# Causal attention in one megakernel: q and k projected once per batch and copied by DMA into packed tiles, with the next batch's projections placed among the attention steps

### What does this kernel compute?

```python
def _L3_attn_ref(x, W_attn, W_proj):          # x: (4, 1024, 128) here, after a layer norm
    N_HEAD = 4
    hs = C // N_HEAD                          # 32
    qkv = x @ W_attn
    q, k, v = jnp.split(qkv, 3, axis=2)       # each to (B, N_HEAD, T, hs)
    ...
    att = jnp.einsum('bhqd,bhkd->bhqk', q, k) * scale
    att = jnp.where(causal, att, jnp.finfo(att.dtype).min)
    att = jax.nn.softmax(att, axis=-1)
    y = jnp.einsum('bhqk,bhkd->bhqd', att, v)
    y = y.transpose(0, 2, 1, 3).reshape(B, T, C)
    return y @ W_proj
```

### Which lines change?

The q and k projections are no longer repeated by weights. Each is projected once per batch (w_qk has 256 columns instead of 1024) in pieces of 512 tokens, so a batch has 6 pieces instead of 18 units. Each q or k piece is split into a high and a low tile, kept in y, and 64 DMAs a batch, each of 32 partitions x 2 KB (32 for each half of the tokens), copy them from there into the heads' packed tiles. The pieces of the next batch are placed among this batch's steps, at steps 12, 16, 20, 24, 28 and 32, and their evictions one step later. The copies for the next batch start when this batch's last scores have been made. Step 0 waits for the first half's copies, step 16 for the second half's. The transposes of v move to step 2. To free a PSUM bank for the pieces, the output and the turned inverse have one bank each instead of two alternating places, and the inverse is turned earlier. The last batch is a second copy of the step program, without pieces. The last layer's weights are staged in pieces of 512 columns instead of 2048, behind the first batch's copies in SyncE's order. In the last layer, tiles that borrowed w_qk's space get their own.

```diff
-    k.w_qk = Split(k, "w_qk", [P, 2, HEADS, P], ctx)
+    k.w_qk = Split(k, "w_qk", [P, 2, P], ctx)
...
-        w_hi = [flat2(part)[:, i * T:i * T + T] for part in (k.w_qk.hi, k.w_qk.lo) for i in range(RING // 2)]
+        w_hi = [sb(f"weighted_hi{i}", [P, T], F32R)[:] for i in range(RING)]
...
-    UNITS = 18
+    PIECES, WIDE = 6, 512
...
-        qk = [[sb(f"f_{n}{h}", [P, N], F32R) for h in range(HEADS)] for n in "qk"]
...
+        qk = [sb(f"f_{n}", [P, HEADS, N], F32R) for n in "qk"]
+        parts_of = [[k.y[:, (2 * w + low) * N:(2 * w + low + 1) * N].bitcast(F32R) for low in range(2)] for w in range(2)]
...
-        weights = Splitting(k, "f_weights", k.split_last, [k.y[:, i * E * H3:(i + 1) * E * H3] for i in range(2)])
-        of_x, of_hi = sb("f_of_x", [P, 2]), sb("f_of_hi", [P, 2])
...
+        weights = Splitting(k, "f_weights", k.split_last, [sb(f"f_stage{i}", [P, 512]) for i in range(2)])
...
-        OUT, INV = [ps[:, 6 + i, 0:P] for i in range(2)], [ps[:, 6 + i, P:2 * P] for i in range(2)]
+        OUT, INV = ps[:, 6, 0:P], ps[:, 7, 0:P]
...
-        LATE_INV, LATE = 2, 3
+        TAKE_INV, TAKE_OUT = LAG + HEADS + 1, LAG + HEADS + 4
...
-        units = [(2, 0, 0), (2, 0, 1)] + [(w, h, half) for half in range(2) for w in range(2) for h in range(HEADS)]
-        unit_banks = (0, 1, 2, 3, 6, 7)
-        unit_bank = lambda u: ps[:, unit_banks[u % len(unit_banks)]]
-        last_unit = lambda bank: max(u for u in range(UNITS) if unit_banks[u % len(unit_banks)] == bank)
-        TURN_V = 6
-        cols = lambda half: slice(half * 512, half * 512 + 512)
...
+        pieces = [(0, 0), (1, 0), (0, 1), (1, 1), (2, 0), (2, 1)]
+
+        piece_at = lambda n: (n - 12) // 4 if n >= 12 and n % 4 == 0 and (n - 12) // 4 < PIECES else None
+        early_area = lambda p: ps[:, (0, 1, 2, 3, 6, 7)[p]]
+        area = lambda p: ps[:, 7]
+        some_of = lambda i: slice(i * WIDE, i * WIDE + WIDE)
+        LOADS = 16 * 4 * 2 * HEADS
...
             def _(sp):
+                def pack(b):
+                    for half, packed in enumerate((packed0, packed1)):
+                        sp.wait_ge(proj_taken, b * PIECES + 2 * half + 2)
+                        tokens = slice(half * 512, half * 512 + 512)
+                        for h in range(HEADS):
+                            for w in range(2):
+                                for r in range(4):
+                                    part = parts_of[w][r // 2 if w else r % 2]
+                                    sp.dma_start(qk[w][32 * r:32 * r + 32, h, tokens].bitcast(F32),
+                                                 part[32 * h:32 * h + 32, tokens].bitcast(F32)).then_inc(packed, 16)
+
+                pack(0)
                 weights.load(sp)
+                with sp.Fori(1, B) as b:
+                    sp.wait_ge(s_ready, b * STEPS)
+                    pack(b)
...
-                g = nc.gpsimd
-                for r in range(4):
-                    rows = slice(32 * r, 32 * r + 32)
-                    for w, (low, scale) in enumerate(((r % 2, SCALE), (r // 2, 1.0))):
-                        g.memset(of_x[rows, w:w + 1], low * scale).then_inc(consts, 1)
-                        g.memset(of_hi[rows, w:w + 1], (1 - 2 * low) * scale).then_inc(consts, 1)
-
-                pool.wait_ge(consts, 16)
-                weights.split_loaded(pool, g)
+                weights.split_loaded(pool, nc.gpsimd)
...
-                with pe.Fori(0, B) as b:
-                    for u, (w, h, half) in enumerate(units):
-                        if u == TURN_V:
-                            pe.wait_ge(proj_taken, b * UNITS + 2)
-                            pe.wait_ge(added, b * 2 + 1)
-                            for kb in range(QT):
-                                mm = t.transpose(TR[:, kb], vT[:, kb * P:kb * P + P], k.ident[:])
-                            mm.then_inc(v_ready, 1)
-                        if u >= len(unit_banks):
-                            pe.wait_ge(proj_taken, b * UNITS + u - len(unit_banks) + 1)
-                        x = [part[:, bass.ds(b * N + half * 512, 512)] for part in (xT.hi, xT.lo)]
-                        left = (k.w_v.hi[:], k.w_v.lo[:]) if w == 2 else (k.w_qk.hi[:, w, h], k.w_qk.lo[:, w, h])
-                        product(t, unit_bank(u), left, x).then_inc(proj_ready, 1)
...
+                def project(b, p, into):
+                    w, i = pieces[p]
+                    x = [part[:, bass.ds(b * N + i * WIDE, WIDE)] for part in (xT.hi, xT.lo)]
+                    left = (k.w_v.hi[:], k.w_v.lo[:]) if w == 2 else (k.w_qk.hi[:, w], k.w_qk.lo[:, w])
+                    product(t, into, left, x).then_inc(proj_ready, 1)
+
+                def batch(b, last):
+                    def turn_v():
+                        pe.wait_ge(proj_taken, b * PIECES + PIECES)
+                        pe.wait_ge(added, b * 2 + 1)
+                        for kb in range(QT):
+                            mm = t.transpose(TR[:, kb], vT[:, kb * P:kb * P + P], k.ident[:])
+                        mm.then_inc(v_ready, 1)
...
-                        if n < 4:
-
-                            pe.wait_ge(proj_taken, b * UNITS + last_unit(n) + 1)
-                        elif n == 4:
-                            pe.wait_ge(proj_taken, b * UNITS + UNITS)
+                        if n == 0:
+                            pe.wait_ge(packed0, b * LOADS + LOADS)
+                        elif n == NARROW:
+                            pe.wait_ge(packed1, b * LOADS + LOADS)
...
-                            t.matmul(into, qk[0][h][:, qi * P:qi * P + P], qk[1][h][:, some],
+                            t.matmul(into, qk[0][:, h, qi * P:qi * P + P], qk[1][:, h, some],
...
-                        if qi >= 2:
-                            pe.wait_ge(y_taken, b * QT + qi - 1)
+                        if qi:
+                            pe.wait_ge(y_taken, b * QT + qi)
...
-                                mm = t.matmul(OUT[qi % 2][rows], val[:, kb, rows], turnedT(n)[:, place(n, kb)],
+                                mm = t.matmul(OUT[rows], val[:, kb, rows], turnedT(n)[:, place(n, kb)],
...
-                        t.transpose(INV[qi % 2], inv_wide[:, qi % 2].rearrange("p h d -> p (h d)"), k.ident[:]).then_inc(i_ready, 1)
+                        if qi:
+                            pe.wait_ge(i_taken, b * QT + qi)
+                            if not last:
+                                pe.wait_ge(proj_taken, (b + 1) * PIECES + min(max(qi - 1, 0), PIECES))
+                        t.transpose(INV, inv_wide[:, qi % 2].rearrange("p h d -> p (h d)"), k.ident[:]).then_inc(i_ready, 1)
 
                     for n in range(STEPS + OUT_LAG):
+                        if n == LAG:
+                            turn_v()
                         if n < STEPS:
                             scores(n)
                         if 0 <= n - LAG < STEPS:
...
-                            if i == 3:
+                            if i == 0:
                                 turn_inv(qi)
+                        if piece_at(n) is not None and not last:
+
+                            pe.wait_ge(i_taken, b * QT + (n - OUT_LAG) // 4 + 1)
+                            project(b + 1, piece_at(n), area(piece_at(n)))
...
+                for p in range(PIECES):
+                    project(0, p, early_area(p))
+                pe.wait_ge(proj_taken, PIECES)
+                with pe.Fori(0, B - 1) as b:
+                    batch(b, False)
+                batch(B - 1, True)
...
-                with dve.Fori(0, B) as b:
-                    for u, (w, h, half) in enumerate(units):
-                        if w < 2:
-                            dve.wait_ge(hi_taken, b * 2 * 2 * HEADS + u - 1)
-                            part = qk[w][h][:, cols(half)]
-                            v.scalar_tensor_tensor(part, unit_bank(u), of_x[:, w:w + 1], part.bitcast(F32), ALU.mult,
-                                                   ALU.add).then_inc(proj_taken, 1)
-                        else:
-                            dve.wait_ge(proj_ready, b * UNITS + u + 1)
-                            v.tensor_copy(vT[:, cols(half)], unit_bank(u)).then_inc(proj_taken, 1)
-
...
+                def low(b, p, of):
+                    w, i = pieces[p]
+                    if w < 2:
+                        hi, lo = (part[:, some_of(i)] for part in parts_of[w])
+                        dve.wait_ge(hi_taken, b * 4 + p + 1)
+                        v.scalar_tensor_tensor(lo, of, 1.0 if w else SCALE, hi.bitcast(F32), ALU.mult,
+                                               ALU.subtract).then_inc(proj_taken, 1)
+                    else:
+                        dve.wait_ge(proj_ready, b * PIECES + p + 1)
+                        v.tensor_copy(vT[:, some_of(i)], of).then_inc(proj_taken, 1)
+
...
-                    for n in range(STEPS + OUT_LAG + LATE):
+                    for n in range(STEPS + OUT_LAG + 1):
```

(100 more changed lines are left out.)

### What did one profiled run look like?

How to read it: one execution, slowest core, us unless ns; L and a number is a source line. 1 busy time by engine, 2 the same in 40 slices (tenths; PEclk the granted TensorE clock), 3 DMA queues, 4 the chain that set the end, 5 groups by cost and what they waited for, 6 DMA issues and landing times. The chain is left out here.

```text
span 1170.2 us, 21411 instructions
## 1 busy us (share of the span) xinstructions
PE 957.2 (82%) x6680; PEld 754.0 (64%) x6682; DVE 790.0 (68%) x1958; ACT 632.7 (54%) x1465; POOL 293.6 (25%) x301
## 2 busy tenths in 40 slices
PE   3499999874563979999951799999989677999998
PEld 3377887753452978788740567666666455777775
DVE  3465766686566834444338787878878755888987
ACT  0044443343433044444435786868768566888885
POOL 1498300133100767777743400000000000000000
PEclk8899999977576579999985799999999778999999
DMA  9704200000002011111133100000000006444340
GB/s 384 285 13 146 73 0 1 1 1 0 1 1 72 1 39 52 52 52 49 52 98 76 75 2 1 0 0 0 0 0 0 1 9 140 91 115 110 90 81 19
DMA packets 33853, 63.84 MB, mean 55 GB/s; under 512 B 4450, under 2 KB 18162, under 8 KB 32264
## 3 DMA queue, kind: packets, MB, share of 16 engines
q1 hardware_dynamic: 29192, 53.74, 15.4%
q0 software_dynamic: 4608, 9.45, 2.8%
HBM read 54.13 MB, written 9.04 MB: 54 GB/s over the span
## 5 line engine op out<-in xcount | busy, mean ns | idle before, releaser
L2008 DVE TENSOR_REDUCE f_neg_max<-psum 128x1 f32<-128x128 f32 (+7 forms) x128 | 95.6, 752 | 17.1 <-PE psum L1936 15.5
L1710 ACT ACTIVATE e_hid<-psum,f_b 128x512 f32<-128x512 f32 x128 | 87.7, 691 | 33.0 <-PE psum L90 30.9
L999 PE MATMUL psum<-ident,y 128*128 128x128 f32 x128 | 33.2, 410 | 84.9 <-ACT y L959 84.2
L2064 ACT ACTIVATE f_prob<-psum,f_neg_max 128x128 f32<-128x128 f32 (+7 forms) x128 | 95.2, 745 | 12.6 <-DVE f_neg_max L2008 11.0
L1950 PE MATMUL psum<-ident,f_prob 128*128 128x128 f32 x576 | 91.6, 287 | 10.8 <-ACT f_prob L2064 9.0
L1778 DVE TENSOR_TENSOR e_weighted<-e_hid,e_gate_all 128x512 f32<-128x512 f32 x128 | 87.6, 685 | 11.0 <-DMA e_gate_all<-gate_rows 11.0
L1510 DVE TENSOR_TENSOR e_hid<-e_gate,psum 128x342 f32<-128x342 f32 x72 | 36.8, 512 | 81.2 <-ACT e_gate L1464 77.0
L999 PEld LDWEIGHTS psum<-ident,y 128*128 128x128 f32 x128 | 21.7, 206 | 96.4 <-ACT y L959 95.8
L1469 ACT COPY e_hidT<-psum 128x128 f32<-128x128 f32 (+1 forms) x216 | 42.7, 270 | 67.7 <-PE psum L1412 67.7
L1371 POOL DMA_INDIRECT y_rows<-e_y_out,e_scatter_to x72 | 71.2, 989 | 29.8 <-issue 19.8
L1367 POOL DMA_INDIRECT e_x_in<-x_rows,e_gather_from x72 | 70.0, 972 | 26.9 <-issue 26.9
(11 more groups left out here) (396 smaller groups left out, 2684.6 us busy)
## 6 DMA issues: line engine op xcount, KB each, us to landing
e_gate_all<-gate_rows SPq DMA_DIRECT2D x16, 1024.0 KB, 11.2
conv_xs<-in_x_rows SPq DMA_DIRECT2D x8, 1152.0 KB, 20.1
conv_taps<-in_taps SPq DMA_DIRECT2D x8, 512.0 KB, 20.6
b_stage<-in_w SPq DMA_DIRECT2D x4, 684.0 KB, 4.1
conv_x<-in_x_conv SPq DMA_DIRECT2D x1, 2048.0 KB, 16.8
resid<-in_x_tok SPq DMA_DIRECT2D x1, 2048.0 KB, 17.6
x_rows<-y SPq DMA_DIRECT2D x1, 2048.0 KB, 8.7
e_xT_hi<-y_rows SPq DMA_DIRECT2D x4, 512.0 KB, 6.9
```

What stands on the lines that cost most here:

```text
L999: mm = t.transpose(ps[:, m, b * P:b * P + P], xh[:, m * B + b], k.ident[:])
L1710: s.activation(hid[n % HID][:], ps[:, n % 4], ACT.Gelu, bias=k.f1_b[:, n:n + 1]).then_inc(hid_taken, 1)
L2008: v.tensor_reduce(neg_max[:, n:n + 1], sc(n), AX.X, ALU.max, negate=True).then_inc(max_ready, 1)
L2064: s.activation(prob[n % 4][:, 0:(n // HEADS + 1) * P], sc(n), ACT.Exp, bias=neg_max[:, n:n + 1], accum_out=total[:, n:n + 1]).then_inc(pro ...
```

### What were the times without the change?

| quantity | value |
|---|---|
| median of 3 executions | 1172.7 us (1170.06 to 1173.03) |
| the profiled execution | 1171.95 us, span 1170.2 us |
| TensorE busy over the span | 957.2 us (82%) |
| VectorE, ScalarE busy | 790.0 us (68%), 632.7 us (54%) |
| causal attention, from its first projections to the last residual add | about 653 to 924 us of the span |

### What was predicted before the run?

TensorE, nearly always busy, sets the time by program order at batch boundaries. Gaining 9.3 us and losing 6.5 nets 2.8 at each of three (8.4); first batch loses 3, inverse returns 1: about 6 less, 1167 us, range 1156 to 1182.

### Faster or slower?

Change in run time: +5.7%.

| | before | after |
|---|---|---|
| median | 1171.38 us | 1237.58 us |
| ratio | 1 | 1.057 (95% interval 1.0554 to 1.0586) |
| profiled span | 1170.2 us | 1234.5 us |
| VectorE busy | 790.0 us | 755.8 us |
| ScalarE busy | 632.7 us | 600.8 us |

The account below looks back on a forecast made before the run.

Parts of the forecast that it names:

- 0.39 us from issue to issue: SyncE's packing copies at batch boundaries: first half's 32 take 12.5 us, land near 726.7 us; scores begin about 9.3 us earlier.
- just in time: Second half of the packing copies: lands near 739 us, as the first piece needs it.
- an issue of 0.46 us or more: SyncE's copies, way to slower: scores only 7 us earlier, second half 2 us later, about 1180 us; chance of slower 0.28.
- TensorE would idle before the scores: Batch boundary: TensorE idles about 4 us before the scores while waiting for the first half's copies.
- The pieces: Among the steps: evictions delay the row maximum, 0.75 to 1.5 us for each of four, 0.7 for v's two; 6.5 us a batch.
- The first batch: Start of the stage: loses about 3 us, its copies exposed behind fewer projections.
- The earlier inverse: Tails of the four batches: turning the inverse earlier gives back about 1 us in all.
- The removal of 13.6 us of projections: Three batch boundaries: the projections from 722.46 to 736.01 us, ahead of the next scores, are taken out.

### Why was the prediction wrong?

The forecast was 1167 us, a little faster; the kernel takes 1238 us.

**Main cause.** SyncE issues the packing copies one after another at 0.63 us each, so a batch's 64 copies take 41.5 us (739.90 to 781.40 us in the second batch), and they can begin only when the previous batch's last scores are made. With the copies of batches 2 to 4 left out, so that these use the first batch's q and k, the kernel took 1175.1 us against 1237.6: the later copies cost 62 us, nearly as much as the whole loss of 66 us. It is the number of issues that counts: with as many copies of half the size the time was 1237.5 us (a single run), with half as many of double the size 1209.0 us.

**The step that failed: 0.39 us from issue to issue.** The prediction took it from two loads of other forms, which held SyncE for 0.34 and 0.45 us, and it measured 0.63 us. At 0.39 us the first half would have been there 14.5 us after the last maximum; it took 22.5 us (739.8 to 762.3 us). The kernel before had needed 23.8 us for that way (712.2 to 736.0 us), so the scores begin only 1.3 us earlier, and not 9.3. The first row maximum gained a little more, 3.4 us (25.8 to 22.4 us after the last one, and 2.6 us at the first batch boundary), because it no longer stands behind evictions of the projections on VectorE.

The trace of the kernel before held a warning: eight issues of 512 KB in a row, into the tiles e_xT, took 1.7 us or more each from the fourth on.

```profile
606.12 0.38 SPq L1556 DMA_DIRECT2D e_xT_hi<-y_rows  x1
606.55 0.58 SPq L1556 DMA_DIRECT2D e_xT_lo<-y_rows  x1
...
608.41 1.67 SPq L1556 DMA_DIRECT2D e_xT_lo<-y_rows  x1
```

**The second half "just in time".** The prediction had the second half of the copies land just as the first piece needed them, and this hung on the same number. The second half landed near 783 us, when the steps had waited since about 775.7: from step 12 to 13 the changed kernel takes 9.8 us instead of 1.3 in the second batch. The last batch, which has no pieces, waits at step 16 instead:

```profile
945.53 0.79 PE L1943 MATMUL psum<-f_k,f_q 128*128 128x512 f32 x1 [4.91 <-DMA f_k<-y]
```

The prediction had named the direction (an issue of 0.46 us or more) and put 1180 us on it. The measured 0.63 us lies well above that, and a slower issue counts twice: 32 times in the wait for the first half, and again 32 times in the wait for the second, which was to hide behind only about 13 us of steps.

**The clock behind the waits.** The prediction noted that TensorE would idle before the scores, and gave the clock no term. TensorE ran no matmul for 11 us; the windows of the changed kernel show what was granted (window and its length, busy time of PE, PEld, DVE, ACT and POOL in us, then the granted clock, the DMA share and GB/s):

```profile
750.00:760.00 10.00, 1.27 (x12) 1.08 (x10) 1.38 (x2) 0.00 (x0) 0.00 (x0) 0.81 0.46 105
760.00:765.00 5.00, 2.70 (x13) 2.51 (x13) 0.58 (x2) 0.91 (x4) 0.00 (x0) 0.50 0.46 104
765.00:770.00 5.00, 4.24 (x21) 3.32 (x21) 2.93 (x10) 3.75 (x13) 0.00 (x0) 0.51 0.46 104
```

A share of 0.50 is 1.2 GHz. Steps 0 to 12 take 11.3 us instead of 8.6, and without the later copies 9.4 us. So about 1.9 us of this stretch belong to the waits and the clock behind them; how much to the clock alone was not separated. The same windows show the DMA engines under half busy (0.46) while everything waits for copies.

**The pieces: a little low in size, and the mechanism only in part.** The prediction took 6.5 us a batch, all of it for evictions that delay the row maximum on VectorE. With the pieces left out on top of the later copies the batch falls from 59.9 to 52.0 us and the kernel from 1175.1 to 1149.0 us: 7.9 us a batch by the periods, 26 us in all. The stretch of steps 16 to 31 goes from 27.0 to 32.2 us with them. In the kernel before TensorE was busy for 26.84 of its 26.89 us there, VectorE for 24.18 and ScalarE for 21.44. With the pieces TensorE works 29.9 us and idles 2.3 us. So 3.0 of the 5.2 us are TensorE's own work on the pieces, for which the prediction had no term, and the rest is idle time of TensorE. That the evictions cause this idle time fits, but was not shown by itself.

**The first batch: direction right, size wrong.** The prediction took 3 us. The first maximum comes 9.5 us later (680.6 against 671.1 us, 0.9 us of it from ahead of the stage), and the stretch from step 12 to 13 loses another 8.6 us (9.85 against 1.29 us), since 64 copies stand exposed behind 6 pieces.

**The earlier inverse.** The prediction had it give back about 1 us over the four tails. It gave nothing that can be seen: from the last maximum to the end of the output projection the changed kernel takes 11.5 us in the first three batches, which have the last piece there, and 10.7 us in the last batch, where the kernel before took 10.5 us in each.

**What was right.** The removal of 13.6 us of projections at each boundary is real. Without later copies the time from the last maximum of a batch to the first of the next shrinks from 25.8 to 12.2 us, by 13.6 us. But 5.3 us come back in steps 16 to 31, 1.6 us from step 12 to 13 and 0.8 us in steps 0 to 12, which leaves 6.0 us a batch (65.9 against 59.9 us). Batches 2 and 3 gain this much each. The first maximum comes 9.6 us later there, though, and the first batch, with its copies exposed, takes 72.6 instead of 66.9 us. So that kernel still takes 1.0031 times the kernel before: in this form the change had nothing to give even with free copies after the first batch.

**Issues from two engines.** With GpSimd issuing the second half, the kernel fell from 1237.6 to 1216.6 us. The Trainium skill, "DMA: Bandwidth & Descriptors", section "Issuing engines are not separate DMA queues", says that issuing from several engines only saves the sequencer's time to initiate a DMA, "which is usually small relative to the DMA itself". For one copy this trace agrees, with 0.59 us of issue against 2.0 us to the landing. For 64 of them issued one after another it was the limit. The same section states that all issuers end on the same DMA engines and interleave. That fits the other observation, that SyncE's groups of four took up to 4.33 us instead of 2.49 us while GpSimd issued too, but which shared part slowed them was not isolated.

**Open.** Why these copies hold SyncE for 0.59 us each was not isolated. Their size is ruled out, while the memories at both ends and the 32-partition shape are not. Nor is it the form of a DMA alone: the 64 KB load of the last layer's gate weights held SyncE for 0.34 us in the kernel before, where it came after a long pause, and for 0.58 us in the changed kernel, where it fills another tile and stands directly behind the packing copies:

```profile
698.55 0.59 SPq L1898 DMA_DIRECT2D f_k<-y  x1
699.19 0.58 SPq L154 DMA_DIRECT2D f_stage<-in_gate  x1
```

### What carries over to other kernels?

Before replacing engine work by many small DMAs, multiply the number of issues by the issue time of exactly that form, and compare the product with the time in which they may run. Take the time from like DMAs that are issued in a row, as one issue after a pause can be shorter (0.34 against 0.58 us here), and if there are none, treat it as the widest term of the sum. Bytes and DMA share do not show this limit: the DMA engines were 46% busy while TensorE stood still. And work moved from an exposed stretch into steps where TensorE is full returns only the difference, here 13.6 us taken out and 7.9 us put in.

### What was not expected of the hardware?

- An issue of a 32-partition copy from one on-chip tile to another costs SyncE 0.63 us from start to start, at 32, 64 and 128 KB alike; GpSimd issues the same 64 KB copy every 0.49 us (1.96 us for four), half of what its indirect DMAs took in the same program (0.97 to 0.99 us).
- The same 64 KB load of weights held SyncE for 0.34 us after a pause and for 0.58 us directly behind such copies.
- With both engines issuing, SyncE's 32 issues of a half took 22.9 us instead of 20.1 us in the third batch, with groups of four at up to 3.9 us there and 4.3 us in the second batch, though both kernels move the same bytes.
